# Cross-attention, routing and experts on one core: another order of steps within an attention group, padding stores on two queues, gates first in the expert stage's queue

**Trace summary.** How to read it: one execution, slowest core, us unless ns; L and a number is a source line. 1 busy time by engine, 2 the same in 40 slices (tenths; PEclk the granted TensorE clock), 3 DMA queues, 4 the chain that set the end, 5 groups by cost and what they waited for, 6 DMA issues and landing times. The chain is left out here.

```text
span 1197.7 us, 28080 instructions
## 1 busy us (share of the span) xinstructions
PE 955.3 (80%) x9160; PEld 717.2 (60%) x9161; DVE 619.5 (52%) x1460; ACT 509.7 (43%) x930; POOL 495.9 (41%) x632
## 2 busy tenths in 40 slices
PE   5889889888973199999999999999967776716555
PEld 2446545544652088888888888888845554415444
DVE  5444455355324166565654544545347777752257
ACT  2444334444231044334343443434345666635435
POOL 4323552343134799999800000000048888830034
PEclk8789689689665599999999999999988788767879
DMA  6555365355213601111111111111042232648923
GB/s 187 175 164 193 102 216 186 98 178 187 63 66 113 232 28 54 44 44 53 35 53 44 44 52 35 53 35 53 27 127 91 91 101 79 220 153 338 423 109 115
DMA packets 100059, 139.50 MB, mean 116 GB/s; under 512 B 9885, under 2 KB 86072, under 8 KB 95770
## 3 DMA queue, kind: packets, MB, share of 16 engines
q1 hardware_dynamic: 92802, 120.97, 30.1%
q0 software_dynamic: 6144, 16.79, 4.3%
q10 hardware_dynamic: 1048, 0.92, 0.2%
HBM read 97.93 MB, written 40.71 MB: 116 GB/s over the span
## 5 line engine op out<-in xcount | busy, mean ns | idle before, releaser
L1322 ACT ACTIVATE e_gel<-bank,e_gbt,e_gst 128x256 f32<-128x256 f32 x312 | 159.0, 560 | 68.0 <-PE bank L1289 67.4
L1301 PE MATMUL bank<-ws,e_gh 128*128 x624 | 170.4, 273 | 15.0 <-issue 9.0
L1287 PE MATMUL bank<-e_xh,ws 128*128 128x256 f16 x624 | 171.0, 274 | 0.1
L1288 PE MATMUL bank<-e_xl,ws 128*128 128x256 f16 x624 | 170.6, 273 | 0.0
L1289 PE MATMUL bank<-e_xh,ws 128*128 128x256 f16 x624 | 170.5, 273 | 0.0
L1302 PE MATMUL bank<-ws,e_gh 128*128 x624 | 170.4, 273 | 0.0
L1303 PE MATMUL bank<-ws,e_gl 128*128 x624 | 170.1, 273 | 0.0
L609 ACT ACTIVATE p<-bank 77x512 f32<-77x512 f32 x128 | 74.6, 591 | 167.5 <-PE bank L955 167.4
L559 POOL DMA_INDIRECT xs_d<-h,sc x64 | 63.6, 993 | 155.4 <-DVE sc L768 139.9
L1555 POOL MEMSET c_mhalf<- 128x2 f32 x1 | 0.1, 100 | 278.6 <-POOLq L1211 278.6
L1352 DVE TENSOR_TENSOR e_gl<-e_gel,e_gh 128x1024 f16<-128x1024 f32 x78 | 111.8, 1433 | 2.7
(11 more groups left out here) (237 smaller groups left out, 2070.6 us busy)
## 6 DMA issues: line engine op xcount, KB each, us to landing
toe<-toe_d SPq DMA_DIRECT2D x32, 1024.0 KB, 13.6
wf<-in_w SPq DMA_DIRECT2D x16, 1024.0 KB, 8.2
e_xr<-xs_d SPq DMA_DIRECT2D x39, 256.0 KB, 2.7
ys_d<-e_yo SPq DMA_DIRECT2D x39, 256.0 KB, 2.2
q<-qx_d SPq DMA_DIRECT2D x32, 192.0 KB
xa<-in_x SPq DMA_DIRECT2D x8, 512.0 KB, 4.1
qx_d<-qh SPq DMA_DIRECT2D x32, 128.0 KB
x<-in_x SPq DMA_DIRECT2D x8, 512.0 KB, 4.9
```

What stands on the lines that cost most here:

```text
L1287: pe.matmul(out, wh, xh[:, b, k], start=k == 0, stop=False)
L1288: pe.matmul(out, wh, xl[:, b, k], start=False, stop=False)
L1301: pe.matmul(out, gh[:, 1 - b, f, at], wh, start=f == 0, stop=False)
L1322: act.activation(gel[:, f // 4, f % 4], bank_u[f // 2 % 2][:, (f % 2) * TR:(f % 2 + 1) * TR], ACT.Gelu, bias=gbt[:, b, f:f + 1], scale=gst ...
```

**Starting point.**

| what | value |
|---|---|
| median of 3 runs | 1205.22 us (1202.3 to 1206.78) |
| the profiled execution's own time | 1199.49 us |
| its span | 1197.7 us |
| TensorE (PE) busy | 955.3 us, 80% |
| VectorE (DVE) busy | 619.5 us, 52% |
| ScalarE (ACT) busy | 509.7 us, 43% |
| GpSimd (POOL) busy | 495.9 us, 41% |
| DMA, mean | 116 GB/s |

**Reference program.**

```python
x = x + xattn(layernorm(x), ctx, Wq, bq, Wkv, bkv, Wo, bo)    # 16 heads of 16, 77 keys
x = x + moe(layernorm(x), ...)                                # 8 experts, top 2, and a shared one
x = x + fourier_mix(layernorm(x), ctx, weight, kp_w, kp_b)
x = x + layernorm(x) @ sign(W).T

# moe: 
probs = softmax(x @ router_w + router_b); p, i = top_k(probs, 2); p /= sum(p)
for e in range(8):
    moe += combine[..., e] * (gelu((x @ w1[e] + b1[e]) * gate[e]) @ w2[e] + b2[e])
```

**Patch.** Five parts:

- TensorE's output projection of the second half, `out1`, stands at step 4 and not at 6; VectorE's residual of it, `res1`, at step 5 and not at 7.
- In ScalarE's list `mts` stands ahead of `h2` and `y0` within its step, and not behind them.
- In VectorE's list `res1` and `rec0` stand ahead of the maxima within their step.
- VectorE zeroes the padding tile and writes `ends` within its last `place`, ahead of the last slots, and the 8 padding stores are issued by SyncE (even experts) and ScalarE (odd ones).
- In the expert block SyncE loads biases `b1` and `gate` behind the first tile, then the second tile, then `b2` with a semaphore of its own, and then the 2 x 1 MB of the last expert's weights.

```diff
-PE_AT = {"at": 0, "out0": 0, "pf": 1, "q": 2, "r1": 3, "out1": 6, "mm": 6, "ct": 11, "lg": 13, "r0": 14}
+PE_AT = {"at": 0, "out0": 0, "pf": 1, "q": 2, "r1": 3, "out1": 4, "mm": 6, "ct": 11, "lg": 13, "r0": 14}
-DVE_AT = {"res0": 1, "pf": 1, "rec1": 2, "place": 3, "y1": 4, "ql": 4, "mxd": 6, "res1": 7, "st_a": 9, "rec0": 10,
+DVE_AT = {"res0": 1, "pf": 1, "rec1": 2, "place": 3, "y1": 4, "ql": 4, "mxd": 6, "res1": 5, "st_a": 9, "rec0": 10,
@@ sync, end of the first block; the odd e are issued by act behind its last body
-            for e in range(E):
+            for e in range(0, E, 2):
                 end = sp.value_load(ends[0:1, e:e + 1], min_val=0, max_val=ZROW - TR)
                 sp.dma_start(xs_d[bass.ds(end, TR), :]..., zero...).then_inc(tail.sem, 16)
@@ scalar, body: moved from behind "eg" to ahead of "h2"
+                    for part in range(2):
+                        if n == ACT_AT[f"mts{part}"] and has(s):
+                            at = slice(part * HALF, (part + 1) * HALF)
+                            wait(act, mt_ps, mt_ps.at(s, part + 1))
+                            wait(act, m_st[part], m_st[part].at(s, 0))
+                            act.activation(mts[:, at], bank_a[0][0:H, at], ACT.Copy, scale=1.0 / PSC).then_inc(mt_s.sem, 1)
                     if n in (ACT_AT["h2"], ACT_AT["h2"] + 1) and has(c):
@@ vector, place
+                if i == NG - 1:
+                    wait(dve, p_ex, p_ex.at(NG, 0))
+                    dve.memset(zero[:, :], 0.0).then_inc(zero_d.sem, 1)
...
+                if i == NG - 1:
+                    ch.wait()
+                    dve.tensor_copy(ends[:, :], cnt[0:1, :]).then_inc(ends_d.sem, 1)
@@ vector, body
+                    if n == DVE_AT["res1"] and has(c):
+                        residual(c, 1)
+                    if n == DVE_AT["rec0"] and has(i):
+                        sums(i, 0)
                     if DVE_AT["mxd"] <= n < DVE_AT["mxd"] + 8 and has(s):
                         for u in (2 * (n - DVE_AT["mxd"]), 2 * (n - DVE_AT["mxd"]) + 1):
                             maxima(s, u)
@@ experts, sync
             load(0, 0)
+            for dst, src in ((b1, a["b1"]), (gate, a["gate"])):
+                sp.dma_start(dst, src).then_inc(c_ld.sem, 16)
+            load(1, 1)
+            sp.dma_start(b2.rearrange("p e d -> p (e d)"), a["b2"].partition_broadcast(P)).then_inc(b2_ld.sem, 16)
             sp.dma_start(wf[:, E - 1, 0:4]...).then_inc(last_ld.sem, 16)
             sp.dma_start(wf[:, E - 1, 4:8]...).then_inc(last_ld.sem, 16)
-            for dst, src in ((b1, a["b1"]), (gate, a["gate"]), (b2.rearrange("p e d -> p (e d)"), a["b2"].partition_broadcast(P))):
-                sp.dma_start(dst, src).then_inc(c_ld.sem, 16)
@@ experts, vector: c_ld is waited for with 2 * 16, b2_ld at tile 1
```

More of the change, by code:

```diff
@@ L646, in body @@
                         act.activation(eg[:, :], gap[:, :], ACT.Exp).then_inc(eg_d.sem, 1)
[L647 to L652, removed]
             def rows(x):
@@ L671, in _ @@
                 body(i)
+            act.wait_ge(zero_d.sem, 1)
+            act.wait_ge(ends_d.sem, 1)
+            for e in range(1, E, 2):
+                end = act.value_load(ends[0:1, e:e + 1], min_val=0, max_val=ZROW - TR)
+                act.dma_start(xs_d[bass.ds(end, TR), :].rearrange("(t p) n -> p t n", p=P), zero.unsqueeze(1).to_broadcast([P, TR // P, D])).then_inc(tail.sem, 16)
         @block.vector
@@ L856, in body @@
                             maxima(s, u)
-                    if n == DVE_AT["res1"] and has(c):
-                        residual(c, 1)
                     if n == DVE_AT["st_a"] and has(s + 1):
@@ L862, in body @@
                         stats(s + 1, xa, sta, mva, range(GT), bna, mv_a)
-                    if n == DVE_AT["rec0"] and has(i):
-                        sums(i, 0)
                     if n == DVE_AT["logits"] and has(c):
@@ L880, in _ @@
             ch = Count(dve, step)
-            dve.memset(zero[:, :], 0.0).then_inc(zero_d.sem, 1)
-            dve.tensor_copy(ends[:, :], cnt[0:1, :]).then_inc(ends_d.sem, 1)
             dve.wait_ge(const_ld.sem, 16)
@@ L1201, in experts @@
     last_ld = sig("e_last_ld")
+    b2_ld = sig("e_b2_ld")
     ws, wf = g["ws"], g["wf"]
@@ L1220, in body @@
             def body(i, b):
-                if exists(i + 2, count):
+                if exists(i + 2, count) and not (isinstance(i, int) and i == -1):
                     load(i + 2, b)
@@ L1352, in body @@
                         dve.tensor_tensor(gl[:, b, part], gel[:, c], gh[:, b, part], ALU.subtract).then_inc(g_l.sem, 1)
+                if isinstance(i, int) and i == 1:
+                    dve.wait_ge(b2_ld.sem, 16)
                 if exists(i - 1, count):
@@ L1362, in _ @@
             dve.memset(warm[:, :], 0.0).then_inc(pre.sem, 1)
-            dve.wait_ge(c_ld.sem, 3 * 16)
+            dve.wait_ge(c_ld.sem, 2 * 16)
             dve.tensor_scalar(gs[:, :, :], gate[:, :, :], 1.0 / WS, None, ALU.mult).then_inc(gs_d.sem, 1)
```

**Forecast.** The prediction took TensorE to bound both places the change touches. It summed 18 us (hole), 13 us (clock) and 9 us (entry) to 40 us, so 1165 us, with a range from 1138 to 1188 us.

**After the run.** The edit saved 3.3% of the run time.

The kernel takes 1163.78 us as a median of 4 runs (1161.05 to 1171.43), against 1206.0 us (1202.3 to 1207.43) before. The ratio is 0.9665, with a 95% interval of 0.9613 to 0.9716: faster by 3.3%, or 42.2 us between the medians. The profiled execution of after took 1164.68 us, near its median. That of before took 1199.49 us, 6.5 us under its median. The two traces can therefore show only 34.8 us of the 42.2.

The account below looks back on a forecast made before the run.

Parts of the forecast that it names:

- The hole: Attention groups, TensorE's wait ahead of the second half of the bounds: under 1 us left, 18 us saved together.
- The clock: Attention groups, behind that wait: a shorter standstill spares part of the low clock; 13 us counted, at about even chances.
- The entry: Start of the expert block: with the second tile earlier in the queue, its transposes start about 9 us earlier.
- The paddings: Padding stores run beside the last scatters, which stay where they are: 0 to 1 us.
- The sum: Whole kernel: 18 + 13 + 9 = 40 us saved, so 1165 us.
- The way to the other side: New orders block VectorE and ScalarE; each attention group loses 2 us net, entry's 9 us eaten: about 1212 us (slower: 0.04).

**Why the prediction was right, and where its terms were off.**

The prediction was 1165 us with a range of 1138 to 1188; measured were 1163.78 us. The main cause is the one it named. In six of the eight attention groups TensorE stood still for 3.1 to 3.4 us until ScalarE had copied the first half of the bounds (`mts`), and in five of these six holes the granted clock fell from 1.00 to 0.50 (in the sixth case it had fallen 1.2 us ahead of the hole). The change shortens the hole to 0.5 us. In the traces the attention block is 29.9 us shorter: 21.1 us of it are idle time of TensorE, 8.7 us busy time at a better clock. With both halves of the new order alone, the kernel took 1168.49 us, 38.6 us less than before; with the new order of loads at the experts' entry alone it took 1199.85 us, 7.3 us less (3 to 8 us).

- **The hole (18 us foretold).** TensorE's waits for the copy fell from 19.8 to 2.8 us in the six groups, 17 us, and all its idle time in the block by 21.1 us. The mechanism was as told: the earlier residual brings the norm's factors before ScalarE asks, and the copy no longer stands behind four activations. Both are needed to close the hole: ScalarE's order alone left 1.9 us a group and took 1183.16 us, the earlier residual alone left 1.5 us and took 1184.39 us. By all of TensorE's idle time, though, the earlier residual alone won as much over six groups (15.1 us) as the whole change (15.0 us); what ScalarE's order added to it shows in the busy time, 216.0 us at a clock of 0.81 with the earlier residual alone and 207.3 us at 0.85 with both.
- **The clock (13 us, at even chances).** TensorE's busy time for the same products fell by 10.4 us in six groups, at a mean clock of 0.87 instead of 0.79, and by 8.7 us in the whole block, so the term was somewhat too large. That the standstill is behind the fall was a guess from one row, and its size was counted from no row. A run of the old kernel with 22 dummy products in the hole, with nothing else moved, kept the clock at 1.00 through that point (in one of six groups it fell 2 us later, in a wait of 1.44 us) and took 1195.15 us, 12 us less. What was not foreseen is that the clock falls at other places too, and not in each group: after the change two groups with equal work and the same short waits (none over 0.9 us) took 32.9 and 41.7 us. Such a swing of 8.8 us is more than the 5 us a group that the prediction allowed. In the old kernel the clock is 0.53 over the 24 us that follow a hole of 3.34 us. The Trainium skill, "TensorE: Matmul & The Clock Gate", part on HAM oscillation, describes a kernel whose waits for DMA bring the clock down again and again; this trace agrees, though here the wait is for ScalarE. The groups' means of 0.74 to 1.00 are mixtures of 0.50 and 1.00, as windows of 2 us show. The same page of the Trainium skill, Part 1, says that this gate knows two states only, and this trace agrees.
- **The entry (9 us).** This is the term that was mis-sized most. The step was that the second tile, moved ahead of the 2 MB of weights in the queue, would let the experts start about 9 us earlier, and that this was the gain. The first expert product came 11.7 us closer to the block's start, more than foretold. But the sum stopped there. The third tile still stood behind the last expert's 2 MB of weights and the shared expert's loads; TensorE waited 5.75 us for it, and with slower products behind that hole 7.3 us of the 11.7 came back. 4.4 us were left. Moving the third tile ahead too took the hole away and shortened the traced span by 7.2 us; the medians, 1160.21 and 1163.78 us, differ by 3.6 us, which is within their spread.
- **The paddings (0 to 1 us).** Nothing that shows: the last scatter's issue stands 6.5 us ahead of the next block with all stores on one queue as with two.
- **The sum.** 40 us were foretold, and the medians differ by 42.2 us, but the traces of the two kernels account for 34.8 us: 21.1 us of idle time where 18 were foretold, 8.7 us by the clock where 13 were, 4.4 us at the entry where 9 were, and 0.5 us later. Part of the near hit is luck: the terms missed in both directions, and the profiled execution of before was 6.5 us faster than its median; where that time goes in the other executions no trace shows.
- **The way to the other side** (VectorE and ScalarE, blocked by their new orders, make each group lose more than it gains) didn't come. Its nearest traces are two waits of TensorE's output projection for `y`, 2.7 us together.

**What to carry to other kernels.**

When one engine feeds the bottleneck engine a small result in the middle of its list, look at what stands in front of that small step in program order, and at what that in turn waits for. Here both had to go, each alone was worth 23 to 24 us, and together they were worth 38.6 us and not 47. Why not more is only in a small part explained: the waits at the hole fell by 8.5 and 10.7 us alone and by 17.0 us together.

A hole on TensorE has two prices, the hole and the clock behind it; judge the second over several groups and runs, as its share differs from group to group. And when a load is moved up in a queue, ask for the next load of the same kind: the wait may only move on to the next tile.

**What the runs showed of the hardware.**

- The clock fell without any hole. In the kernel before, TensorE was busy for all of the 12 us from 176 to 188 us, and yet the clock, back at 1.00 at 182 us, fell again at about 184 us. The 16 products of 8 columns each for the router's logits began at 182.38 us:

```profile
182.00:184.00 2.00, 2.00 (x26) 1.86 (x18) 0.86 (x2) 1.17 (x3) 0.00 (x0) 1.00 0.00 0
184.00:186.00 2.00, 2.00 (x12) 1.58 (x12) 1.60 (x17) 1.27 (x3) 0.00 (x0) 0.58 0.04 8
```

  With the hole filled by dummy products it fell at the same kind of place, from 1.00 to 0.57 (mean of 144 to 154 us), while TensorE was busy for 9.95 of 10 us; its last wait of any length, 1.44 us, had ended at 139.56 us. In the kernel before the clock was 0.53 for 24 us behind the hole though TensorE was busy for 22.92 of them. A full busy column in the profile is no sign of a full clock. That the logits' products are the cause is not shown.
- The same order of work doesn't always give the same clock. The attention code of the whole change and of the run with the two halves alone is the same but for its very end, and the six groups took 215.55 and 221.52 us at clocks of 0.87 and 0.85. Other pairs of traces with the same attention code agree: 215.55 and 215.52 us with the third tile moved or not, 240.98 and 240.92 us with the new order of the experts' loads or without. Within the four runs of the kernel after, 1161.05 us went with a mean clock of 0.881 over the whole program, and 1171.43 us with 0.865. What decides it, no run shows.
- Issuing a load can itself take long, and by very different amounts. SyncE's two issues of the shared expert's weights took 1.23 us together in the trace before and 5.21 us in the trace after, behind the same 2 MB of weights and 1 MB of biases and one tile more, in another order:

```profile
404.20 1.23 SPq L1234 DMA_DIRECT2D swf<-in_sw  x2
```

```profile
374.03 5.21 SPq L1246 DMA_DIRECT2D swf<-in_sw  x2
```

  With the new order of the experts' loads alone they took 2.38 us, with the third tile moved ahead too 3.79 us. What makes them slow, no run shows. In the trace after it is part of why the third tile was issued only at 383.58 us.
